# A graph network on one core: the last block of rows in two parts, and the bias added ahead

**Trace summary.** One profiled execution on the slowest core, in us unless ns is written; L12 is line 12 of the kernel. 1 busy time (PEld: TensorE's weight loads), 2 busy tenths in 40 slices (PEclk: granted clock), 3 DMA queues, 4 the chain that ended last, 5 costly groups with the idle time before them and its releaser, 6 DMA issues.

```text
span 1451.3 us, 12040 instructions
## 1 busy us (share of the span) xinstructions
PE 1410.7 (97%) x5056; PEld 558.4 (38%) x5056; DVE 705.3 (49%) x503; ACT 62.5 (4%) x110; POOL 37.6 (3%) x25
## 2 busy tenths in 40 slices
PE   4999999999999999999999999999999999999997
PEld 2333233343333443444433443444433443333332
DVE  5322431625455746938915653835726915544234
ACT  1210000000000000000000000000000000000000
POOL 2100000000000000000000000000000000000020
PEclk9999999999999999999999999999999999999999
DMA  9999999998996986967964999989999999999998
GB/s 371 420 421 403 422 387 421 392 422 368 400 421 268 421 343 259 422 245 291 384 250 160 423 393 369 397 340 423 361 358 421 393 333 422 422 422 405 407 421 338
DMA packets 77030, 542.07 MB, mean 373 GB/s; under 512 B 9392, under 2 KB 9392, under 8 KB 11440
## 3 DMA queue, kind: packets, MB, share of 16 engines
q1 hardware_dynamic: 76032, 541.10, 92.0%
q10 hardware_dynamic: 944, 0.20, 0.1%
HBM read 539.16 MB, written 2.10 MB: 373 GB/s over the span
## 4 chain that ended last, share of the span: by engine, by line
PE 92%; DMA 6%; ACTq 0%; DVE 0%; issue 0%; ACT 0%; DVEq 0%
PE acc L192 72%; PE side L192 16%; DMA ring<-in_adj 5%; PE prod L250 2%; PE turned L244 1%; DMA bias<-in_b 1%; PE side L274 1%; PE acc L283 1%; PE prod L259 1%; ACTq L618 0%; ACT cat L612 0%; DVE square L524 0%; DVE centred L521 0%; DVE square L518 0%; DVE xres L527 0%
## 5 line engine op out<-in xcount | busy, mean ns | idle before, releaser
L192 PE MATMUL acc<-ring,cat 128*128 128x512 f32 (+1 forms) x3296 | 1090.9, 596 | 7.7 <-DMA ring<-in_adj 5.9
L192 PEld LDWEIGHTS acc<-ring,cat 128*128 128x128 f32 (+1 forms) x3296 | 430.0, 164 | 640.6 <-issue 623.7
L464 DVE SCALAR_TENSOR_TENSOR tally<-ring,tally 128x2048 bf16<-128x2048 f32 x241 | 552.5, 2292 | 248.7 <-DMA ring<-in_adj 235.4
L192 PE MATMUL side<-ring,cat 128*64 128x512 f32 x1152 | 257.3, 596 | 1.3 <-DMA ring<-in_adj 1.3
L192 PEld LDWEIGHTS side<-ring,cat 128*64 128x64 f32 x1152 | 78.8, 137 | 155.5 <-issue 151.5
L512 DVE TENSOR_TENSOR partial<-partial,side 128x512 f32<-128x512 f32 x35 | 24.1, 688 | 161.1 <-PE side L192 161.1
L670 POOL TENSOR_TENSOR rstd<-var,minus_half 128x8 f32<-128x8 f32 x16 | 26.2, 1639 | 1338.4 <-DVE var L443 1338.4
L490 DVE TENSOR_TENSOR pre<-acc,partial 64x512 f32<-64x512 f32 x14 | 9.6, 689 | 104.6 <-PE acc L192 104.4
L482 DVE TENSOR_TENSOR pre<-acc,partial 64x512 f32<-64x512 f32 x16 | 11.0, 688 | 95.7 <-PE acc L192 95.5
L449 DVE SCALAR_TENSOR_TENSOR node<-centred,rstd 128x512 f32<-128x512 f32 x16 | 11.1, 693 | 45.7 <-PE turned L244 32.1
L461 DVE TENSOR_SCALAR tally<-ring 128x2048 bf16<-128x2048 f32 x15 | 18.4, 1224 | 29.3 <-DMA ring<-in_adj 29.1
(11 more groups left out here) (48 smaller groups left out, 193.8 us busy)
## 6 DMA issues: line engine op xcount, KB each, us to landing
ring<-in_adj SPq DMA_DIRECT2D x512, 1024.0 KB, 12.3
xres<-in_x SPq DMA_DIRECT2D x8, 256.0 KB, 15.2
out<-xres SPq DMA_DIRECT2D x8, 256.0 KB, 16.5
w0a<-in_w ACTq DMA_DIRECT2D x2, 16.0 KB, 6.3
w0x<-in_w ACTq DMA_DIRECT2D x2, 16.0 KB, 7.8
w1a<-in_w ACTq DMA_DIRECT2D x2, 16.0 KB, 7.5
w<-in_w ACTq DMA_DIRECT2D x2, 16.0 KB, 8.9
w1x<-in_w ACTq DMA_DIRECT2D x2, 16.0 KB, 9.7
```

Of the source, the lines that this page charges most:

```text
L192: return nc.tensor.matmul(out, weights, ring[:, n % RING, s, half * HALF:(half + 1) * HALF], start=start, stop=False, skip_group_check=True)
L464: nc.vector.scalar_tensor_tensor(out=dst[:, :], in0=tiles, scalar=0.0, in1=dst[:, :], op0=ALU.not_equal, op1=ALU.add).then_inc(counted, 1)
```

**Old kernel.**

| what | us or share |
|---|---|
| median of 3 runs | 1451.93 (1451.44 to 1454.02) |
| the profiled execution: time / span of the trace | 1453.13 / 1451.3 |
| TensorE matmul busy | 1410.7 (97%) |
| VectorE busy | 705.3 (49%) |
| chain that ended last: TensorE / DMA | 92% / 6% of the span |
| DMA over the span | 542.07 MB, mean 373 GB/s |

**Task.**

```python
deg = jnp.maximum((adj != 0).astype(jnp.float32).sum(-1), 1.0) ** (-0.5)
h = jnp.maximum(_layernorm(x), 0.0)
for k in range(2):                       # x: 8192 x 64, adj: 8192 x 8192, all float32
    h = jnp.tanh(jnp.concatenate([adj @ h, h], axis=1) @ W0[k])
x = x + h
h = jnp.maximum(_layernorm(x), 0.0)
x = x + jnp.maximum((h - deg[:, None] * (adj @ h)) @ W1 + b, 0.0)
```

**Modification.** The first seven rows are finished ahead of the next `take_column`, their transposes come one pair earlier, and the bias is added to `cat`'s part by itself, which leaves three operations in `finish`. The last row block, 7, has functions of its own: each pair's matmuls are cut into two parts of 256 nodes in each half, which go to two banks (the second pair of `acc`); each part is added to `partial`, transposed into a bank of its own (`turned` and `prod`), finished in three operations of 256 elements, and stored by itself.

```diff
@@ -13,6 +13,7 @@
 BLK = 1024
 KT = BLK // P
 HALF = BLK // 2
+QUARTER = BLK // 4
 QT = KT // 2
 PAIRS = KT // 2
 RING = 13
@@ -106,6 +107,7 @@
         act_t = sb("act_t", [P, HALF])
         centred = sb("centred", [P, GW])
         square = sb("square", [P, GW])
+        biased = [node, centred]
         total = sb("total", [P, KT])
         negmean = sb("negmean", [P, KT])
         sqsum = sb("sqsum", [P, KT])
@@ -160,6 +162,11 @@
         column_added = sem("column_added")
         degree_ready = sem("degree_ready")
         out_step = sem("out_step")
+        bias_added = sem("bias_added")
+        last_part = sem("last_part")
+        last_added = sem("last_added")
+        last_turned = sem("last_turned")
+        last_step = sem("last_step")
 
         block = ctx.enter_context(nc.Block())
 
@@ -326,8 +333,36 @@
             def out_turn(r):
                 pe.wait_ge(column_added, COLUMN[(1, r, 0)] + 1)
                 if r > 0:
-                    pe.wait_ge(out_step, 4 * r - 3)
+                    pe.wait_ge(out_step, 3 * r - 2)
                 turn(partial[:, r, :])
+
+            def last_column():
+
+                pe.wait_ge(agg3_kept, 2 * (LAST - 1))
+                for c in range(PAIRS):
+                    if c == 1:
+                        out_turn(LAST - 1)
+                    load = PAIRS * LOAD[(1, LAST, 0)] + c
+                    pe.wait_ge(ring_full[load % RING], 16 * (load // RING + 1))
+                    for part in range(2):
+                        for s in range(2):
+                            k = 2 * c + s
+                            w = weights_of(0, k, 0, F)
+                            for half in range(2):
+                                lo, hi = part * QUARTER, (part + 1) * QUARTER
+                                mm = nc.tensor.matmul(acc[1][part][half * F:(half + 1) * F, 0:QUARTER], w,
+                                                      ring[:, load % RING, s, half * HALF + lo:half * HALF + hi],
+                                                      start=(k == 0), stop=False, skip_group_check=True)
+                        if c == PAIRS - 1:
+                            mm.then_inc(last_part, 1)
+                pe.wait_ge(out_step, 3 * LAST - 2)
+                for part in range(2):
+                    pe.wait_ge(last_added, part + 1)
+                    for m in range(2):
+                        lo = part * QUARTER + m * P
+                        mm = nc.tensor.transpose((turned, prod)[part][:, m * P:(m + 1) * P],
+                                                 partial[:, LAST, lo:lo + P], ident[:, :])
+                    mm.then_inc(last_turned, 1)
 
             pe.wait_ge(const_made, 4)
             prepare_turn(0)
@@ -420,9 +455,9 @@
                     stream((1, row, col), both(acc[0], col == LAST))
                     summed[0] = pairs[0]
             g2_kept(0)
-            for down in range(NB):
-                down_column(down, 0, {2: lambda: out_turn(down - 1)} if down > 0 else {})
-            out_turn(LAST)
+            for down in range(LAST):
+                down_column(down, 0, {1: lambda: out_turn(down - 1)} if down > 0 else {})
+            last_column()
 
         @block.vector
         def _(dve):
@@ -511,21 +546,47 @@
                     dve.wait_ge(column_added, COLUMN[(1, down, col)])
                     nc.vector.tensor_tensor(dst, dst, src[:, :], ALU.add).then_inc(column_added, 1)
 
+            def add_bias(r):
+                dve.wait_ge(cat_kept, 3 * NB + 2 * (NB - r))
+                nc.vector.tensor_tensor(by_tile(biased[r % 2]), cat_part(r, 0),
+                                        bias[:, :].unsqueeze(1).to_broadcast([P, KT, F]), ALU.add).then_inc(bias_added, 1)
+
             def finish(r):
                 dve.wait_ge(turned_done, 3 * NB + r + 1)
                 if r > 0:
-                    dve.wait_ge(out_step, 4 * r)
+                    dve.wait_ge(out_step, 3 * r)
                 nc.vector.tensor_tensor(by_tile(square), by_tile(turned), spread(degree[:, r * KT:(r + 1) * KT]),
                                         ALU.mult).then_inc(out_step, 1)
-                dve.wait_ge(out_step, 4 * r + 1)
-                nc.vector.tensor_tensor(by_tile(centred), by_tile(square), cat_part(r, 0),
-                                        ALU.add).then_inc(out_step, 1)
-                dve.wait_ge(out_step, 4 * r + 2)
-                nc.vector.tensor_tensor(by_tile(square), by_tile(centred),
-                                        bias[:, :].unsqueeze(1).to_broadcast([P, KT, F]), ALU.add).then_inc(out_step, 1)
-                dve.wait_ge(out_step, 4 * r + 3)
+                dve.wait_ge(out_step, 3 * r + 1)
+                dve.wait_ge(bias_added, r + 1)
+                nc.vector.tensor_tensor(square[:, :], square[:, :], biased[r % 2][:, :], ALU.add).then_inc(out_step, 1)
+                dve.wait_ge(out_step, 3 * r + 2)
                 nc.vector.scalar_tensor_tensor(out=nodes_of(r), in0=by_tile(square), scalar=0.0, in1=nodes_of(r),
                                                op0=ALU.max, op1=ALU.add).then_inc(out_step, 1)
+
+            def finish_last():
+                r = LAST
+                dve.wait_ge(column_added, COLUMN[(1, LAST, 0)])
+                for part in range(2):
+                    lo, hi = part * QUARTER, (part + 1) * QUARTER
+                    dve.wait_ge(last_part, part + 1)
+                    dst = partial[:, r, lo:hi]
+                    nc.vector.tensor_tensor(dst, dst, acc[1][part][:, 0:QUARTER], ALU.add).then_inc(last_added, 1)
+                dve.wait_ge(out_step, 3 * LAST)
+                dve.wait_ge(bias_added, r + 1)
+                for part in range(2):
+                    lo, hi = part * QUARTER, (part + 1) * QUARTER
+                    scale = degree[:, r * KT + part * QT:r * KT + (part + 1) * QT].unsqueeze(2).to_broadcast([P, QT, F])
+                    work, node_x = square[:, lo:hi], xres[:, r * GW + lo:r * GW + hi]
+                    dve.wait_ge(last_turned, part + 1)
+                    nc.vector.tensor_tensor(work.rearrange("p (k f) -> p k f", f=F),
+                                            (turned, prod)[part][:, 0:QUARTER].rearrange("p (k f) -> p k f", f=F),
+                                            scale, ALU.mult).then_inc(last_step, 1)
+                    dve.wait_ge(last_step, 3 * part + 1)
+                    nc.vector.tensor_tensor(work, work, biased[r % 2][:, lo:hi], ALU.add).then_inc(last_step, 1)
+                    dve.wait_ge(last_step, 3 * part + 2)
+                    nc.vector.scalar_tensor_tensor(out=node_x, in0=work, scalar=0.0, in1=node_x,
+                                                   op0=ALU.max, op1=ALU.add).then_inc(last_step, 1)
 
             for w in (w0a, w0x, w1a, w3):
                 nc.vector.memset(w[:, :], 0.0).then_inc(blank_made, 1)
@@ -595,10 +656,13 @@
             dve.wait_ge(invroot_ready, 1)
             nc.vector.tensor_scalar(degree[:, :], degree[:, :], -1.0, None, ALU.mult).then_inc(degree_ready, 1)
             dve.wait_ge(degree_ready, 2)
+            add_bias(0)
             for row in range(1, NB):
-                take_column(row, 0)
+                add_bias(row)
                 finish(row - 1)
-            finish(LAST)
+                if row < LAST:
+                    take_column(row, 0)
+            finish_last()
 
         @block.scalar
         def _(act):
@@ -688,10 +752,14 @@
                              adj_d[(row * NB + col) * PAIRS + n % PAIRS]).then_inc(ring_full[n % RING], 16)
                 if n % 2 == 1 and 2 + n // 2 < NB:
                     load_x(FIRST[2 + n // 2])
-            for r in range(NB):
-                sp.wait_ge(out_step, 4 * r + 4)
+            for r in range(LAST):
+                sp.wait_ge(out_step, 3 * r + 3)
                 sp.dma_start(out_d[:, r * GW:(r + 1) * GW], xres[:, r * GW:(r + 1) * GW]).then_inc(out_stored, 16)
-            sp.wait_ge(out_stored, 16 * NB)
+            for part in range(2):
+                lo, hi = LAST * GW + part * QUARTER, LAST * GW + (part + 1) * QUARTER
+                sp.wait_ge(last_step, 3 * part + 3)
+                sp.dma_start(out_d[:, lo:hi], xres[:, lo:hi]).then_inc(out_stored, 16)
+            sp.wait_ge(out_stored, 16 * (NB + 1))
 
 
 def kernel(**inputs):
```

**Outcome.** New time over old: 0.9974, so close to no change.

| what | before | changed |
|---|---|---|
| median of 22 runs, us | 1452.41 (1450.29 to 1455.28) | 1448.22 (1446.45 to 1451.62) |
| ratio of the times | 1 | 0.9974, 95% interval 0.9968 to 0.9981 |
| profiled execution: time / span, us | 1453.13 / 1451.3 | 1449.97 / 1448.1 |
| last pair: start of its matmuls, us | 1440.46 | 1440.85 |
| "tail": from there to the end of the span, us | 1451.3 - 1440.46 = 10.84 | 1448.1 - 1440.85 = 7.25 |

The change is faster by 0.26% (0.19% to 0.32%), which is 3.8 us of 1452.41 (2.8 to 4.6). In the two traces the tail is shorter by 10.84 - 7.25 = 3.59 us, which lies inside that interval. The spans differ by 3.2 us only, because the last pair of the changed kernel began 0.39 us later in its profiled execution. The ratio is worked out from undisturbed executions alone, and it is not the quotient of the two medians (0.9971).

A forecast was written before the change was run, and what follows sets the result against it. The prediction took the last load and the work that must follow it to set the end: matmuls to 1442.55, transposes and handover to 1442.95, six operations to 1445.65, store to 1448.05, 3.25 us off the span, so 1448.7 us, range 1447.6 to 1449.9.

The forecast's parts named there:

- the last load: Start of the final stretch: TensorE waits for it and starts the last pair at 1440.46; no change to that time expected.
- row 6 would be turned after pair 0 and finished before pair 3 lands: In row 7's column: row 6's VectorE work and the bias adds leave the stretch behind the last load.
- The sum from the last pair's start: From 1440.46: matmuls to 1442.55, transposes and handover to 1442.95, six operations to 1445.65, last store to 1448.05.
- matmuls: Last pair on TensorE: same columns in twice as many instructions, say 0.1 us more than 1.96, to about 1442.55.
- handover to the first operation: After the last matmuls: two transposes, half of 0.66 us, with the handover make 0.4; part 1's add runs beside them.
- six operations: Row 7's finish on VectorE: 256 elements each at 0.418 us and 0.03 of gap make 2.7 us, to 1445.65.
- store: The last store, at the end of the span: half as large, but kept at 2.4 us, to 1448.05.
- The saving: At the end of the kernel: 3.25 us off the span, called close to the bound of 0.2% (2.9 us).
- a gain over 0.2%: Whole kernel: faster was given chance 0.60, within 0.2% 0.36, slower 0.04.
- The way to a slower kernel: Cut pairs on TensorE: unhidden weight loads make a pair 3.06 us, over the loads' 2.45; time 1452.3 us; slower: chance 0.04.

**Why the prediction was right.**

The main cause of the gain is that VectorE's four operations on row 6 no longer stand between the last column add and row 7's operations. With row 6 finished ahead of that add (and transposed one pair earlier), and nothing else of the change, the time from the start of the last pair's matmuls to the end (the tail) fell from 10.84 to 8.70 us; the whole change makes it 7.25. With row 6 put back behind the add in the changed kernel, the tail was 9.31. On top of the new order, the bias added ahead took the tail from 8.70 to 8.01, one operation of 0.69 us, and the two parts of the last row took it from 8.01 to 7.25.

Point by point:

- The prediction took the last load as the start of the stretch that counts, and as unmoved by the change. In the traces the last pair started at 1440.46 before and 1440.85 after, and in four kernels that hold only some of the pieces anywhere from 1438.40 to 1440.79. Most of that scatter is older than the code that was changed, as an operation on `degree` shows that is the same in all six kernels (the first line is the kernel before, the second the changed one):

```profile
1366.87 0.15 DVE L475 TENSOR_TENSOR degree<-degree,prod 128x8 f32<-128x8 f32 x1
1366.40 0.15 DVE L510 TENSOR_TENSOR degree<-degree,prod 128x8 f32<-128x8 f32 x1
```

  In the other four it starts at 1364.52 to 1366.03. From there to the issue of the last load it is 49.09 or 49.10 us in all six traces. From that issue to the landing it is 24.46 us before, 25.31 in the changed kernel, and 24.74 to 25.62 in the other four. So counted from the `degree` operation the last load landed 0.85 us later in the changed kernel, and its trace is shorter by 2.73 us (84.43 to 81.70), not by the tail's 3.59. The kernels that keep the old order, with the parts alone (24.95) and with parts and bias (24.83), have a later landing too, so the order alone does not explain it. Why it varies is open, and that the change leaves the landing alone is not shown. The times of the 22 runs, which include it, put the whole saving at 3.8 us.
- It said that row 6 would be turned after pair 0 and finished before pair 3 lands. It was turned at 1435.11 and finished at 1437.95; the matmuls of pair 3, the last, began at 1440.85.
- The sum from the last pair's start was 7.59 us (1448.05 - 1440.46), and 7.25 was measured. Its terms: matmuls 2.09 forecast, 1.95 measured; handover to the first operation 0.40 forecast, 0.50 measured; six operations 2.70 forecast, 2.59 measured; store 2.40 forecast, 2.21 measured. The handover was the one term that was too short, and there the mechanism was a little off: the forecast had the first part's transposes set it, with the second part's add beside them. In the trace the add set it. The first part's transposes were done at 1443.16 (1442.72 + 0.44), but VectorE had the second part's add first, which ran from 1442.84 to 1443.26, and took up the first part at 1443.30.
- The forecast time of 1448.7 us was 0.5 above the measured 1448.22. That it came so near is in part luck: the saving was taken off 1451.93, the median of three runs, where 22 runs gave 1452.41, so a base that was 0.5 too low made up for part of a saving that was too small. The saving was put at 3.25 us and came out as 3.59 in the tail and 3.8 by the ratio (2.8 to 4.6). The forecast tail was too long by 0.34 us: 0.19 in the store and 0.14 in the matmuls, while the errors of the other two terms (0.11 and -0.10) cancel. The forecast gave 0.60 to a gain over 0.2% and called it close; 0.26% was measured, with an interval that reaches down to 0.19%.
- The way to a slower kernel that the prediction named was that the doubled weight loads would no longer hide and a pair would take 3.06 us. It takes 1.95: the sixteen weight loads of a cut pair were busy for 1.49 us of it, beside the matmuls. The Trainium skill ("TensorE: Matmul & The Clock Gate", Step-by-step: what each phase is for) says that the next weights can load while the present matmul runs; the trace agrees, with 1.95 us cut and 1.94 uncut.
- What the prediction didn't say is how the gain divides. Its sum held the parts' overlap and row 6's leaving in one chain. Taken alone they are not alike: in the tail the order alone is worth 2.14 us, the parts alone -0.11 us. The parts pay 0.76 us only once row 6 is out of the way, since an early part is of no use to a VectorE that is busy with another row. Likewise the bias added ahead is worth 0.69 us when only row 7 is in the tail. Where row 6 is there too, with the old order and two parts, it takes the tail from 10.95 to 9.31, 1.64 us (one operation of 512 elements and two of 256).

**What to carry to other kernels.**

Before the last piece of work is cut finer, look in the chain at what its engine is still doing when that piece arrives: here it was work of the piece before, for which the engine had had idle time earlier, and two edited lines put it ahead. A cut costs its fixed share in each operation (0.42 us for half of what takes 0.69), so in these kernels it paid only once VectorE would otherwise have waited. When the start of the tail scatters more than the effect, measure from that start to the end in each trace, and check from an earlier point that all kernels share whether the start itself moved; here the lengths of the tails agreed with the expectations to 0.1 us, where the intervals of the ratios were 0.1% (1.5 us) to either side.

**What the runs showed of the hardware.**

Half of a VectorE operation costs well over half: 512 elements 0.69 us, 256 elements 0.42 us. The Trainium skill ("VectorE: DVE Perf Modes", The TRN2 errata — SBUF-src ops pay a fixed extra latency per instruction) gives (N + 151) / 0.96 ns for a `tensor_tensor` add in fp32, which is 0.69 us for 512 elements and 0.42 for 256 (an estimate from that page); the trace agrees.

A store half as large lands only 0.2 us sooner. The quickest landing of a 256 KB store was 2.0 us in the kernel before, of its eight:

```profile
DMA to landing us min/median/max: 2.0/16.5/24.5
```

The two of 128 KB in the changed kernel took 1.8, by the DMA issues on its page (KB each, median us to landing):

```profile
out<-xres SPq DMA_DIRECT2D x7, 256.0 KB, 17.6
out<-xres SPq DMA_DIRECT2D x2, 128.0 KB, 1.8
```

The median of 17.6 us for the others is not what such a store takes once the loads are done: the first was issued at 1415.9 us, while the last loads, issued ahead of it, were under way until 1440.80. The Trainium skill ("DMA: Bandwidth & Descriptors", Anatomy of one DMA — SWDGE (gpsimd) path) gives 2.0 us fixed plus the bytes at 436 GB/s, for transfers that GpSimd issues. That would be 2.3 us for 128 KB and 2.6 for 256 KB, an estimate from that page. These stores, issued by SyncE, were quicker by 0.5 to 0.6 us, and the difference of 0.3 between the sizes is near the measured 0.2.
